# Cross-attention whose second score product replaces the turning of the probabilities

## The edit

The scores are made a second time with keys and queries swapped, so that keys lie on the partitions and the exponential's result is used by the value product as it stands. The negated maximum of a row, which depends on the query, is written into the queries as a 17th feature (the keys get a 1.0 there), turned together with the 16 others (`turn_low`), and copied with their scale (`copy_low`); the exponential then takes no bias. The plain scores are still made, for the maxima alone. There are now four banks for either kind of score, `ps_o` and `ps_m` are gone, and all guests, sums and products of values use a score bank between its own uses. The values of two steps are multiplied together, a ring of three holds the probabilities, the reciprocal of the sums becomes a logarithm and an exponential on ScalarE, the head copies move from VectorE to ScalarE, and the squares and the scaling of the queries move to GpSimd. The pipeline is one slot deeper. Of the diff only the core stands here; removed lines are left out where the section above shows them.

```diff
         STEPS = B * Q
+        RING = 3
...
-        spaced = sb("spaced", [P, ST, H1, G])
+        spaced = [sb(f"spaced{i}", [P, ST, H1, G]) for i in range(2)]
         qT = [sb(f"qT{i}", [P, Q, S]) for i in range(2)]
-        peak = [sb(f"peak{j}", [P, 2]) for j in range(N)]
-        prob = [sb(f"prob{j}", [P, 2, S]) for j in range(N)]
-        probT = [[sb(f"probT{i}{j}", [P, 2, S]) for j in range(N)] for i in range(2)]
+        q_low = [sb(f"q_low{i}", [P, S]) for i in range(2)]
+        probT = [[sb(f"probT{i}{j}", [P, 2 * S]) for j in range(N)] for i in range(RING)]
...
-        ps_t = [pb(f"ps_t{i}") for i in range(2)]
-        ps_o, ps_m = pb("ps_o"), pb("ps_m")
+        ps_t = [pb(f"ps_t{j}") for j in range(N)]
...
+                def square_heads(unit):
+                    pool.wait_ge(q_held.sem, q_held.at(unit, 1))
+                    pool.wait_ge(q_summed.sem, q_summed.at(unit - 1, 1))
+                    nc.gpsimd.tensor_tensor(sq[:], q_tok[:], q_tok[:], ALU.mult).then_inc(q_squared.sem, 1)
+
+                def scale_heads(unit):
+                    pool.wait_ge(q_rstd.sem, q_rstd.at(unit, 2))
+                    if unit >= 2:
+                        pool.wait_ge(low_turned.sem, low_turned.at(Q * (unit - 2) + Q - 1, 1))
+                    nc.gpsimd.tensor_tensor(spaced[unit % 2][:].rearrange("p t h n -> p (t h) n")[:, :, 0:D1], by_head(q_tok[:]),
+                                            spread(rn[:], D1, 2), ALU.mult).then_inc(q_scaled.sem, 1)
+
...
+                def exps_read(g, n):
+                    if g >= 0:
+                        pe.wait_ge(exp_done.sem, exp_done.at(min(g, STEPS - 1), n if g < STEPS else N))
+
+                def maxima_read(g, n):
+                    if g >= 0:
+                        pe.wait_ge(peaked.sem, peaked.at(min(g, STEPS - 1), n))
+
+                def score_banks_read(g):
+                    i, p = g // Q, g % Q
+                    if p == 0 and is_unit(i - 2):
+                        pe.wait_ge(y_done.sem, y_done.at(i - 2, 1))
+                    if p == 1 and is_unit(i - 1):
+                        pe.wait_ge(added.sem, added.at(i - 1, 1))
+                    if p == 2 and is_unit(i + 2):
+                        pe.wait_ge(n_copied.sem, n_copied.at(i + 2, 1))
+                    if p == 3 and is_unit(i + 3):
+                        pe.wait_ge(x_made.sem, x_made.at(i + 3, 1))
+                    if p == 0 and is_unit(i - 1):
+                        pe.wait_ge(o_done.sem, o_done.at(i - 1, 6))
+                    if p == 2 and is_unit(i):
+                        pe.wait_ge(o_done.sem, o_done.at(i, 3))
...
+                def turned_banks_read(g):
+                    i, p = g // Q, g % Q
+                    if p == 0 and is_unit(i - 1):
+                        pe.wait_ge(o_done.sem, o_done.at(i - 1, 5))
+                    if p == 2 and is_unit(i):
+                        pe.wait_ge(o_done.sem, o_done.at(i, 2))
+                    if p == 3 and is_unit(i + 2):
+                        pe.wait_ge(q_held.sem, q_held.at(i + 2, 1))
+                    if p in (1, 2) and is_unit(i + 1):
+                        pe.wait_ge(q_copied.sem, q_copied.at(i + 1, p))
...
+                def turned_scores(g):
+                    unit, k = g // Q, g % Q
+                    pe.wait_ge(low_copied.sem, low_copied.at(g, 1))
+                    pe.wait_ge(exp_done.sem, exp_done.at(g - 1, N))
+                    turned_banks_read(g - 1)
+                    for u in range(2):
+                        for j in range(N):
+                            rows = slice(j * G, (j + 1) * G)
+                            mm = nc.tensor.matmul(ps_t[j][:, u * S:(u + 1) * S], k_all[rows, k, unit * S + u * P:unit * S + (u + 1) * P],
+                                                  q_low[g % 2][rows, :], start=True, stop=True)
+                            if u:
+                                mm.then_inc(t_ready.sem, 1)
+
+                def turn_low(g):
+                    unit, k = g // Q, g % Q
+                    pe.wait_ge(peaked.sem, peaked.at(g, N))
+                    pe.wait_ge(exp_done.sem, exp_done.at(g - 1, 3))
+                    for t in range(ST):
+                        mm = nc.tensor.transpose(ps_t[2][:, t * P:(t + 1) * P],
+                                                 spaced[unit % 2][:, t, k * N:(k + 1) * N, :].rearrange("p h n -> p (h n)"), ident)
+                    mm.then_inc(low_turned.sem, 1)
+
+                def values(unit, c, g):
+                    exps_read(g, 1)
+                    turned_banks_read(g - 1)
                     for kind in range(2):
...
+                        if kind:
+                            maxima_read(g + 1, 2)
+                            score_banks_read(g - 2)
+                        for odd in range(2):
+                            ring = (Q * unit + 2 * c + odd) % RING
+                            for k in range(2):
+                                for j in range(N):
+                                    of = v_all[:, ST * unit + k, N * c + j, odd, :] if kind else ones[:, odd, :]
+                                    to = ps_s[1] if kind else ps_t[0]
+                                    mm = nc.tensor.matmul(to[j * G:(j + 1) * G, 0:S], of, probT[ring][j][:, k * S:(k + 1) * S],
+                                                          start=(odd == 0 and k == 0), stop=(odd == 1 and k == 1), skip_group_check=True)
+                        mm.then_inc(pv_ready.sem if kind else sums_ready.sem, 1)
+
...
                     def tick(p):
...
+                        g = i * Q + p
+                        if is_step(g + 1):
+                            scores(g + 1)
+                        if is_step(g):
+                            turned_scores(g)
+                        if p == 0 and is_unit(i - 2):
+                            turn_out(i - 2, g)
+                        if p == 0 and is_unit(i - 1):
+                            values(i - 1, 1, g)
                         if p == 1 and is_unit(i - 1):
...
+                            output(i - 1, g)
+                        if p == 2 and is_unit(i + 2):
+                            turn_normed(i + 2, g)
+                        if p == 2 and is_unit(i):
+                            values(i, 0, g)
                         if p == 2 and is_unit(i + 1):
...
+                            turn_heads(i + 1, 1, g)
+                        if p == 3 and is_unit(i + 3):
+                            turn_x(i + 3, g)
+                        if p == 3 and is_unit(i + 2):
+                            project(i + 2, g)
+                        if is_step(g + 1):
+                            turn_low(g + 1)
+                        if p == 1 and is_unit(i + 1):
+                            turn_heads(i + 1, 0, g)
 
                     for p in range(Q):
                         tick(p)
 
                 pe.wait_ge(ones_set, 2)
...
+                for i in range(-3, B + 2):
...
                 def exps(g, j):
...
                     act.wait_ge(t_ready.sem, t_ready.at(g, j + 1))
...
+                    if g >= RING:
+                        done = g - RING
+                        act.wait_ge(pv_ready.sem, pv_ready.at(done // Q, done % Q // 2 + 1))
+                    nc.scalar.activation(probT[g % RING][j][:], ps_t[j][:], ACT.Exp).then_inc(exp_done.sem, 1)
+
+                def copy_low(g):
+                    act.wait_ge(low_turned.sem, low_turned.at(g, 1))
+                    act.wait_ge(t_ready.sem, t_ready.at(g - 2, N))
+                    nc.scalar.activation(q_low[g % 2][:], ps_t[2][:, 0:S], ACT.Identity, scale=cols[:, 4:5],
+                                         bias=cols[:, 3:4]).then_inc(low_copied.sem, 1)
...
+                def hold_heads(unit):
                     act.wait_ge(q_ready.sem, q_ready.at(unit, 1))
...
+                    act.wait_ge(q_scaled.sem, q_scaled.at(unit - 1, 1))
...
+                def copy_heads(unit, t):
+                    act.wait_ge(q_turned.sem, q_turned.at(unit, t + 1))
+                    if unit >= 2:
+                        act.wait_ge(s_ready.sem, s_ready.at(Q * (unit - 2) + Q - 1, N))
+                    nc.scalar.activation(qT[unit % 2][:, :, t * P:(t + 1) * P], ps_t[1][:].rearrange("p (k t) -> p k t", k=Q),
+                                         ACT.Identity, scale=cols[:, 2:3], bias=cols[:, 3:4]).then_inc(q_copied.sem, 1)
+
+                def invert_sums(unit, c):
+                    act.wait_ge(sums_ready.sem, sums_ready.at(unit, c + 1))
+                    act.wait_ge(o_done.sem, o_done.at(unit, 3 * c))
+                    nc.scalar.activation(rec[:], ps_t[0][:, 0:S], ACT.Ln).then_inc(o_done.sem, 1)
+                    act.wait_ge(o_done.sem, o_done.at(unit, 3 * c + 1))
+                    nc.scalar.activation(rec[:], rec[:], ACT.Exp, scale=-1.0).then_inc(o_done.sem, 1)
...
                     def tick(p):
...
+                        g = i * Q + p
```

(122 more changed lines are left out.)

151 lines of the change are left out of this document (37 added, 114 removed).

## The computation

```python
q = (x_query @ Wq).reshape(B, Nq, H, D).transpose(0, 2, 1, 3)
...
q = layernorm(q, ln_g, ln_b)          # over the 16 features of a head
k = layernorm(k, ln_g, ln_b)
q = q * SCALE                         # SCALE = 4
attn = jnp.einsum('bhqd,bhkd->bhqk', q, k)
attn = jax.nn.softmax(attn, axis=-1)
out = jnp.einsum('bhqk,bhkd->bhqd', attn, v)
out = out.transpose(0, 2, 1, 3).reshape(B, Nq, H * D)
return out @ Wp + bp
```

## Baseline

| | before |
|---|---|
| device time, median of 3 (lowest to highest) | 1410.35 us (1405.43 to 1411.65) |
| profiled execution: its own time, and its span | 1412.79 us, 1411.0 us |
| TensorE matmul busy over the span | 1265.0 us, 90% |
| VectorE busy | 648.8 us, 46% |
| ScalarE busy | 670.9 us, 48% |
| GpSimd busy | 360.6 us, 26% |

### Its profile

One profiled execution on the slowest core, in us unless ns is written; L12 is line 12 of the kernel. 1 busy time (PEld: TensorE's weight loads), 2 busy tenths in 40 slices (PEclk: granted clock), 3 DMA queues, 4 the chain that ended last, 5 costly groups with the idle time before them and its releaser, 6 DMA issues.

```text
span 1411.0 us, 22687 instructions
## 1 busy us (share of the span) xinstructions
PE 1265.0 (90%) x7618; PEld 891.8 (63%) x7618; DVE 648.8 (46%) x1518; ACT 670.9 (48%) x1741; POOL 360.6 (26%) x394
## 2 busy tenths in 40 slices
PE   7996889999468888886789999999999999999987
PEld 3554778888445665654356766676766667666665
DVE  1223511011048777874455455555455454554432
ACT  3332344343235666553345555555555555554532
POOL 2000400000222223101444344333344333432310
PEclk9998999999769999999889999999999999999999
DMA  4020649999500000000000000001001000000000
GB/s 163 15 100 27 231 154 331 314 331 312 185 16 9 9 9 9 2 1 1 17 1 1 1 1 1 1 1 46 1 16 41 21 1 9 9 8 8 1 8 23
DMA packets 57807, 85.84 MB, mean 61 GB/s; under 512 B 7484, under 2 KB 45712, under 8 KB 57712
## 3 DMA queue, kind: packets, MB, share of 16 engines
q1 hardware_dynamic: 55072, 77.40, 16.4%
q0 software_dynamic: 2640, 7.21, 1.4%
HBM read 74.38 MB, written 10.22 MB: 60 GB/s over the span
## 4 chain that ended last, share of the span: by engine, by line
PE 38%; issue 9%; POOL 3%; ACT 1%; DVE 1%; POOLq 0%; ACTq 0%; DVEq 0%; PEldq 0%
PE l_bank L1492 8%; PE l_bank L1552 8%; PE l_bank L1562 6%; PE l_bank L1513 3%; PE l_ps_o L1473 3%; PE l_ps_s L1446 3%; PE l_ps_t L1460 2%; PE l_ps_t L1505 2%; POOL l_R L1832 1%; POOL l_prob L1823 1%; PE l_bank L1537 1%; PE l_bank L1531 1%; ACT l_prob L1683 0%; POOL l_R L1845 0%; ACT l_probT L1690 0%
## 5 line engine op out<-in xcount | busy, mean ns | idle before, releaser
L1823 POOL TENSOR_TENSOR l_prob<-l_prob,l_rsum 128x768 f32<-128x768 f32 x64 | 94.1, 1471 | 411.7 <-DVE l_rsum L1909 411.7
L1492 PE MATMUL l_bank<-wqkv,l_hT 128*128 128x512 f32 x384 | 191.9, 627 | 3.8 <-ACT l_hT L1670 3.8
L1552 PE MATMUL l_bank<-l_centred,w 128*128 128x256 f32 (+1 forms) x704 | 161.1, 382 | 1.4 <-ACT l_centred L1736 1.4
L1683 ACT ACTIVATE l_prob<-l_prob,l_peak 128x128 f32<-128x128 f32 (+1 forms) x256 | 114.1, 448 | 74.1 <-DVE l_peak L1902 73.9
L1552 PEld LDWEIGHTS l_bank<-l_centred,w 128*128 128x128 f32 (+1 forms) x704 | 129.0, 188 | 21.2 <-issue 4.5
L1902 DVE CUSTOM_DVE_ANT_0 l_prob<-l_ps_s,l_mask 128x128 f32<-128x128 f32 (+1 forms) x256 | 75.9, 352 | 97.7 <-PE l_ps_s L1446 97.7
L1492 PEld LDWEIGHTS l_bank<-wqkv,l_hT 128*128 128x128 f32 x384 | 69.3, 196 | 72.5 <-issue 71.7
L1087 ACT ACTIVATE h_prob<-h_ps_s,h_peak 128x256 f32<-128x256 f32 x256 | 98.8, 495 | 2.6 <-DVE h_peak L1170 2.6
L967 PE MATMUL h_ps_t<-const,h_prob 128*128 128x128 f32 x512 | 76.1, 282 | 23.1 <-DVE h_probT L1177 20.0
L1562 PE MATMUL l_bank<-l_hid,w 128*128 128x256 f32 (+1 forms) x384 | 95.5, 393 | 0.7 <-DVE l_hid L1956 0.7
L1956 DVE SCALAR_TENSOR_TENSOR l_hid<-l_bank,cols,l_gelu 128x256 f32<-128x256 f32 x96 | 46.3, 482 | 103.3 <-ACT l_gelu L1744 103.3
(11 more groups left out here) (202 smaller groups left out, 2152.1 us busy)
## 6 DMA issues: line engine op xcount, KB each, us to landing
m_w<-W SPq DMA_DIRECT2D x46, 1024.0 KB, 7.7
wqkv<-F_wqkv SPq DMA_DIRECT2D x2, 1536.0 KB, 6.9
sorted_x<-a_zeros SPq DMA_DIRECT2D x1, 2944.0 KB, 12.0
m_b<-b SPq DMA_DIRECT2D x23, 128.0 KB, 8.8
m_xr<-sorted_x SPq DMA_DIRECT2D x23, 128.0 KB, 5.8
sorted_y<-m_y POOLq DMA_DIRECT2D x23, 128.0 KB, 6.3
w<-F_w SPq DMA_DIRECT2D x2, 1386.0 KB, 8.9
a_ctx<-ctxT SPq DMA_DIRECT2D x4, 512.0 KB, 4.5
```

The source lines that it names most:

```text
L1492: mm = nc.tensor.matmul(ps("qkv"[n] + str(t), unit)[:], hT[:, c, t * P:(t + 1) * P], wqkv[:, c, n * INNER:(n + 1) * INNER], start=(c == 0) ...
L1552: mm = nc.tensor.matmul(to[0:m, n * S:(n + 1) * S], w1[:, c, start:start + m], centred[:, c, :], start=(c == 0), stop=(c == C - 1))
L1683: op = nc.scalar.activation(part, part, ACT.Exp, scale=-1.0, bias=peak[g % 2][:, e, w:w + 1], accum_out=sums[g % 2][:, e, w:w + 1])
L1823: nc.gpsimd.tensor_tensor(blocks, blocks, spread(rsum[g % 2][:, :, 1:4], P, 3), ALU.mult).then_inc(prob_done.sem, 1)
```

## Forecast, written ahead of the run

The prediction took TensorE to set the pace in the cross-attention. A four-step unit falling from 30.9 to 28.5 us, 2.4 us times 8, saves 19 us, less about 2 at the start: 1390 us, range 1368 to 1404.

## Timing with the edit

The kernel now needs 3.6% less time.

The changed kernel takes 1359.5 us (median of 4 runs, 1357.49 to 1362.46); the kernel before, run beside it, 1411.0 us (1405.43 to 1411.74). The ratio is 0.9641, 95% interval 0.962 to 0.9662: 51.5 us less. The profiled execution spans 1357.8 us against 1411.0.

A forecast was written before the change was run, and what follows sets the result against it.

The forecast's parts named there:

- The unit of the kernel before: Cross-attention stretch before the change: four steps at 7.7 us each, 30.9 us.
- The step that failed: Two ticks with values: 7.5 to 8.2 us of TensorE work, then waits for exponentials, inverse and product; 9 to 10 us.
- The waits: In ticks with values: waiting for exponentials, then for the inverse and product that free a score bank.
- a block of values and sums: Products over the probabilities of two steps at once, values and sums not shrinking: 4.3 us of TensorE.
- Ticks without values: Steps of the changed cross-attention without a value block: about 4.8 us each.
- The exponential over 512 columns: Four per step on ScalarE, about 0.6 us each, instead of 3.01 us for eight.
- The longer start of the pipeline: Deeper fill and POOL's slower squares at the start: should take about 2 us of the 19 us saved.
- The net saving of TensorE work: Per step: turns of probabilities removed, second scores and turns of low features added; about 0.8 us saved.
- TensorE sets the pace: In the cross-attention stretch TensorE bounds the time: busy 203 of 240 us, VectorE 182, ScalarE 142.
- The slower way: Shared score banks delay the next scores: 2 us per value tick, unit 32.5 us, kernel about 1425 us; slower: 0.08.

## Review

### Why the prediction was wrong

A unit is one batch entry; it has four steps of four heads, and a tick runs from the first score product of one step to that of the next. Guests are a unit's other products and turns (of x, of the projection, of the output) that share the banks of the scores.

**What the outcome rests on.** The kernel became 51.5 us faster mainly because the turning of the probabilities, with its copies, and the reciprocal left the loop that led from one step's scores to the next. In the kernel before that loop ran through VectorE's queue, which was busy for 24.86 of a unit's 31.38 us. With a quarter of the copies' columns, a quarter of the reciprocal's and half of the turns, and everything else as before, the old kernel took 1372.08 us against 1412.62: 40.5 us. The other 11 us are not taken apart by a run: other VectorE work moved to ScalarE and GpSimd, the guests' new banks, the paired values and the deeper pipeline all remain for them, and they also pay for the second set of scores.

**The predicted time** was 1390 us, 30.5 us too long, and the measured 1359.5 us lies below the range of 1368 to 1404. The miss is in the main one term: a unit was put at 28.5 us and took 24.72 us; 3.8 us times eight units is 30 us. Two smaller slips stand beside it. The unit of the kernel before was put at 30.9 us and measures 31.38, and 247 us had been divided by 32 steps, although the first and the last scores lie 31 steps apart. And 1410.35 less 19 and plus 2 is 1393, not 1390.

**The step that failed.** The prediction gave the two of four ticks that multiply the values "9 to 10 us": 7.5 to 8.2 us of TensorE work, then waits for exponentials, and for the inverse of the sums and the product that free a score bank. They took 7.35 and 7.79 us. By the middles of these ranges, about 2.0 of the 3.8 us are waits and 1.7 us are work. The waits, about 1.6 us in each tick by the prediction, measured 0.44 and 0.73 us (TensorE's idle time). TensorE's work measured 6.91 and 7.06 us. In it a block of values and sums lasts 3.66 us (511.44 to 515.10 us on the timeline) and not 4.3; rows that overlap had been added up.

The waits are short for two reasons that lie in the order of the code. The block of values starts after the first exponential of its step, since the sums go into the bank that this one has read; the prediction wrote of exponentials and named no count. Made to wait for the second one, which stands behind a guest's copy, the changed kernel kept 38.0 of its 51.5 us (27.35 us a unit). And the sums come ahead of the value products, so the inverse of 0.8 us hides behind 1.9 us of products. With the sums last it kept 45.3 us (25.88 us a unit). The two additions to a unit, 2.63 and 1.16 us, put on 24.72 give 28.5 us, the prediction's number. Both at once were not run, and the match is partly chance, since part of the prediction's 28.5 us was TensorE work put too high.

**What was right.** Ticks without values were put at 4.8 us and took 4.84 and 4.74. The exponential over 512 columns was put at 0.6 us and took 0.601 on average. The longer start of the pipeline was put at 2 us and took 2.3 (its longer end, 2.2 us more, was left out). The net saving of TensorE work was put at 0.8 us a step and was 0.96.

**Right number, wrong reason.** That TensorE sets the pace was read from its busy time, 203 of 240 us, and does not hold for the kernel before as a whole. With 12 of 16 turns of a step left out, TensorE had 3.67 us less work in a unit, as much as the change removed, and the kernel gained 5.8 us. With TensorE's work kept and the copies cut to a quarter it gained 20.1 us. The saving counted as TensorE work was a stand-in for the loop that the turns and copies lengthened. One of the four ticks is different: the one that also projects the next unit's queries lost 0.81 us with the turns left out and 0.01 us with the short copies. After the change TensorE is busy for 23.27 of 24.72 us, and each of the two waits put back into a value tick lengthened the unit. That its work sets the pace there is likely, but no run took work away from it to show it.

The Trainium skill's page "Perfetto Trace Analysis", in its section "Identifying the Most-Contended Engine", warns that TensorE's matmul occupancy is no good measure of how close it is to its roofline, and takes the arithmetic done against the peak and the busy share of its weight loads instead. The trace of before agrees: by weight loads TensorE stands at 18.89 of 31.38 us, behind VectorE's 24.86.

**The slower way** did not come about: the prediction named 2 us in each value tick, lost while the readers of the guests' results hold up the next scores. The product that frees the score bank holds TensorE up for 0.27 us in one of the two ticks; in the other TensorE waits 0.65 us for a copy of the next unit's heads:

```profile
528.24 1.15 PE L1006 MATMUL h_ps_s<-head_keys,h_qT 32*128 32x256 f32 x16 [0.65 <-ACT h_qT L1197]
```

### What to carry to other kernels

Before counting an engine's saved work as saved time, follow one period of the steady state from an instruction to the same instruction of the next step, and ask which queues it passes; work beside that loop, even on the busiest engine, can buy little (5.8 us here, for as much TensorE work as the change removed), and several short waits in it add up. Where a wait on a counted signal decides a tick, read which count it asks for and what stands between that count and the next on the producing engine: one exponential more cost 13.5 us here. And put the product whose result needs more steps (the sums, with their inverse) first; last, it cost 6.2 us.

### What the runs showed of the hardware

With 12 of 16 turns left out of the kernel before, TensorE's granted clock fell. From 440 to 560 us it was 0.93 of full speed where the kernel before had 1.00, with TensorE busy for 91.69 us against 103.47. It fell in one tick of a unit: after a tick in which TensorE was busy for 4.97 of 8.00 us it was 0.74, and in the next tick 1.00 again. With turns, copies and reciprocal all cut, TensorE was busy for 104.89 of the same 120 us, and the clock stayed at 1.00. The timeline of the run with 12 turns left out shows two equal groups, one at the lower of the two levels (1.2 GHz), one at the higher (2.4 GHz):

```profile
524.14 1.94 PE L982 MATMUL h_ps_o<-h_probT,head_values 128*32 128x256 f32 x16
...
530.97 1.07 PE L982 MATMUL h_ps_o<-h_probT,head_values 128*32 128x256 f32 x16
```

The tick at 0.74 took 6.65 us, 0.19 more than in the kernel before; what it would have taken at full clock was not measured.

VectorE's reciprocal costs far more than the product beside it: 1757 ns over 256 columns and 557 ns over 64, so 6.25 ns for each further column, against 424 ns for a product over all 256 columns. A logarithm and an exponential on ScalarE take 0.37 and 0.42 us for the same sums.
